# Attention rebuilt on rows by DMA and heads in the array's halves, with one pair of PSUM banks for the first pass and two pairs for the second

### What is the reference?

```python
def ffn(x):                                    # 512 -> 1792 -> 512
    nx = x * rsqrt(mean(x * x) + 1e-5) * ln_w
    return (silu(nx @ gate_w.T) * (nx @ up_w.T)) @ down_w.T

def attn(x):
    q, k, v = split(clip(x @ w_qkv.T, -8, 8))
    q, k = layer_norm(q) * q_w + q_b, layer_norm(k) * k_w + k_b    # over all 512, then 32 heads of 16
    s = q @ k.T / 4 + slope[head] * (key - query)                  # ALiBi
    p = softmax(where(key <= query, s, -inf))
    return (p @ v) @ w_out.T

x = x + 0.5 * ffn(layernorm(x))
x = x + attn(layernorm(x))
x = x + 0.5 * ffn(layernorm(x))
```

### What was edited?

Query, key weights are reordered on the host so that dimension comes first, and each normed q and k tile is turned once by TensorE (`turn_qk`, between the q, k, v products), split by ScalarE and VectorE into high and low parts, and kept. The contraction rows of four heads at a time go by DMA from there into a ring of row tiles (`load_rows`), two heads above each other: partitions 0 and 64 onwards. The stacks, the fills, the zeroed `k_t` and the copies out of PSUM are gone. Both passes are matmuls of 52 or 54 rows whose `tile_position` is one half of the array; the two heads of a pair write two banks. A group has 5 units of each pass, each a pair of full banks. The causal mask is written into both banks by bf16 matmuls ahead of the products, in both passes; VectorE then reduces two banks by one or two plain maximum operations. The first pass has one pair of banks (0 and 1), the second two pairs (2 to 5). The maxima are turned by TensorE and go to the row tiles by DMA (`load_max`). The keep-warm matmuls of the first steps are gone, and the loop has 18 steps.

```diff
+PARTS = 3
+SCORE_ROWS = PARTS * HD + 4
+SHIFTED_ROWS = SCORE_ROWS + 2
+HALF = 64
+MAX_UNITS = [[(3, 0, 0)], [(3, 1, 0)], [(2, 0, 0), (0, 0, 384)], [(2, 1, 0), (0, 1, 384)], [(1, 0, 0), (1, 1, 256)]]
+EXP_UNITS = [[(0, 0, 0)], [(0, 1, 0)], [(3, 0, 0), (1, 0, 128)], [(3, 1, 0), (1, 1, 128)], [(2, 0, 0), (2, 1, 256)]]
+NU = 5
+MAX_DIAGONAL = [(3,), (3,), (2, 3), (2, 3), (1, 3)]
+EXP_DIAGONAL = [(0,), (0,), (0, 1), (0, 1), (0, 2)]
+PROBS = 4
...
+        def unit_bank(m):
+            return 0
+        def exp_bank(idx):
+            return EXPB + 2 * (idx % 2)
...
+            def load_rows(e):
+                b, d, slot = e // 4, e % 4, e % RING
+                sp.wait_ge(qk_lo_ready, TILES * (b + 1))
+                if e == 0:
+                    sp.wait_ge(con_copied, 16 * 2)
+                elif e < RING:
+                    sp.wait_ge(qkv_done, 3 * TILES)
+                else:
+                    sp.wait_ge(b_filled, NU * (2 * (e - RING) + 2))
+                for s in range(2):
+                    for tiles, j, order in ((q_rows, 0, (0, 1, 0)), (k_rows, 1, (0, 0, 1))):
+                        for part in range(PARTS):
+                            source = (qkt_hi, qkt_lo)[order[part]][b][j]
+                            sp.dma_start(tiles[slot][HALF * s + HD * part:HALF * s + HD * part + HD, :, :].bitcast(F32),
+                                         source[2 * d + s:P:8, :, :].bitcast(F32)).then_inc(rows_loaded[slot], 16)
+                    at = HALF * s + PARTS * HD
+                    sp.dma_start(q_rows[slot][at:at + 4, :, :].bitcast(F32),
+                                 con_q_rows[d, s]).then_inc(rows_loaded[slot], 16)
+                    sp.dma_start(k_rows[slot][at:at + 6, :, :].bitcast(F32),
+                                 con_k_rows[d, s]).then_inc(rows_loaded[slot], 16)
+            def load_max(G):
+                sp.wait_ge(max_taken, G + 1)
+                for s in range(2):
+                    for part in range(2):
+                        row = HALF * s + SCORE_ROWS + part
+                        first = 2 * QT * (2 * s + part)
+                        sp.dma_start(q_rows[(G // 2) % RING][row:row + 1, 2 * (G % 2):2 * (G % 2) + 2, :].bitcast(F32),
+                                     max_rows[first:first + 2 * QT, G % 2, :]).then_inc(max_loaded[G % 2], 16)
...
+            def qk_high(t, j):
+                act.wait_ge(qk_turned, 2 * t + j + 1)
+                nc.scalar.activation(qkt_hi[t // QT][j][:, :, t % QT * P:(t % QT + 1) * P],
+                                     ps[:, PV + j, :].rearrange("p (k n) -> p k n", k=KC),
+                                     ACT.Copy).then_inc(qk_hi_ready, 1)
...
+            def qk_low(t, j):
+                b, at = t // QT, slice(t % QT * P, (t % QT + 1) * P)
+                dve.wait_ge(qk_hi_ready, 2 * t + j + 1)
+                nc.vector.tensor_tensor(qkt_lo[b][j][:, :, at], ps[:, PV + j, :].rearrange("p (k n) -> p k n", k=KC),
+                                        qkt_hi[b][j][:, :, at].bitcast(F32), ALU.subtract).then_inc(qk_lo_ready, 1)
...
             def take_max(G, n):
                 m = unit_no["A", G, n]
-                qt, heads = a_unit(n)
-                width = P * (qt + 1)
+                banks = ps[:, unit_bank(m):unit_bank(m) + 2, :]
+                dst = row_max[:, G % 2]
                 dve.wait_ge(a_filled, m + 1)
-                for e, hh in enumerate(heads):
-                    taken = maxima_taken(G, n) - len(heads) + e
-                    if taken >= 2:
-                        dve.wait_ge(a_emptied, taken - 1)
-                    nc.vector.tensor_tensor_reduce(
-                        out=y[:, taken % 2, 0:width], in0=ps[:, m % 2, e * width:(e + 1) * width],
-                        in1=mask[:, S - width:S], scale=1.0, scalar=MASKED, op0=ALU.add, op1=ALU.max,
-                        accum_out=row_max[:, G % 2, qt, hh:hh + 1]).then_inc(a_emptied, 1)
-            def shift(G):
-                sq = stack_q[:, G % 3]
-                m = row_max[:, G % 2]
-                dve.wait_ge(a_emptied, maxima_taken(G, A_UNITS - 1))
-                dve.wait_ge(t_filled, fill_no["QA", 1, G] + 1)
-                link(nc.vector.tensor_copy(sq[:, :, :, 4], m))
-                nc.vector.tensor_tensor(sq[:, :, :, 5], m, sq[:, :, :, 4].bitcast(F32),
-                                        ALU.subtract).then_inc(shift_ready, 1)
...
+                if n < 2:
+                    last = nc.vector.tensor_reduce(dst[:, :, n, 3], banks, AXIS.X, ALU.max)
+                elif n < 4:
+                    nc.vector.tensor_reduce(dst[:, :, n - 2, 2], banks[:, :, 0:3 * P], AXIS.X, ALU.max)
+                    last = nc.vector.tensor_reduce(dst[:, :, n - 2, 0], banks[:, :, 3 * P:S], AXIS.X, ALU.max)
+                else:
+                    last = nc.vector.tensor_reduce(dst[:, :, :, 1], banks.rearrange("p s (j n) -> p s j n", j=2),
+                                                   AXIS.X, ALU.max)
+                last.then_inc(a_emptied, 1)
+            def split_max(G):
+                m = row_max[:, G % 2].rearrange("p s j t -> p s (j t)")
+                parts = max_parts[:, G % 2]
+                dve.wait_ge(a_emptied, NU * (G + 1))
+                if G >= 2:
+                    dve.wait_ge(max_turned, G - 1)
+                link(nc.vector.tensor_copy(parts[:, :, 0, :], m))
+                nc.vector.tensor_tensor(parts[:, :, 1, :], m, parts[:, :, 0, :].bitcast(F32),
+                                        ALU.subtract).then_inc(max_ready, 1)
...
+            def turn_qk(t, j):
+                n = 2 * t + j
+                pe.wait_ge(qk_normed, n + 1)
+                if t >= 1:
+                    pe.wait_ge(qk_lo_ready, n - 1)
+                else:
+                    pe.wait_ge(xt_ready, 2 * TILES - 1 + j)
+                for k in range(KC):
+                    last = nc.tensor.transpose(ps[:, PV + j, k * P:(k + 1) * P],
+                                               y[:, (2 * TILES + n) % YS, k * P:(k + 1) * P], ident[:, :])
+                last.then_inc(qk_turned, 1)
...
+            def turn_max(G):
+                pe.wait_ge(max_ready, G + 1)
+                turn_bank_free(("max", G))
+                nc.tensor.transpose(ps[0:32, TB, 0:P],
+                                    max_parts[:, G % 2].bitcast(F32).rearrange("p s a n -> p (s a n)"),
+                                    ident[:, :]).then_inc(max_turned, 1)
...
             def unit_bank_free(m):
-                if m >= 2:
-                    kind, i, j = unit_at[m - 2]
+                if m >= 1:
+                    kind, i, j = unit_at[m - 1]
                     if kind == "A":
-                        pe.wait_ge(a_emptied, maxima_taken(i, j))
+                        pe.wait_ge(a_emptied, NU * i + j + 1)
                     else:
                         pe.wait_ge(x_updated, FFN_UPDATES + QT * i + j + 1)
+                else:
+                    pe.wait_ge(q_var_ready, 2 * (TILES - 1))
...
+            def mask_banks(first, blocks, stationary, moving):
+                step = blocks[-1] - blocks[0] or 1
+                for s in range(2):
+                    at = ps[:, first + s, :].rearrange("p (t n) -> p t n", n=P)[:, blocks[0]:blocks[-1] + 1:step, :]
+                    nc.tensor.matmul(at, stationary[:, :], moving[:, :].unsqueeze(1).broadcast_to([P, len(blocks), P]),
+                                     start=True, stop=False, skip_group_check=True)
+            def mask_a(G, n):
+                m = unit_no["A", G, n]
+                unit_bank_free(m)
+                mask_banks(unit_bank(m), MAX_DIAGONAL[n], ident_bf, mask)
+            def mask_b(G, n):
+                idx = NU * G + n
+                if idx < 2:
+                    pe.wait_ge(q_var_ready, 2 * TILES)
+                    pe.wait_ge(qkv_clipped, TILES)
+                else:
+                    pe.wait_ge(exp_done, idx - 1)
+                mask_banks(exp_bank(idx), EXP_DIAGONAL[n], mask, ident_bf)
             def pass_a(G, n):
                 m = unit_no["A", G, n]
-                qt, heads = a_unit(n)
-                width = P * (qt + 1)
-                if n in (0, 2):
-                    pe.wait_ge(t_emptied, emptied_after["QA", n // 2, G])
-                unit_bank_free(m)
-                nc.tensor.matmul(ps[:, m % 2, 0:len(heads) * width].rearrange("p (h n) -> p h n", n=width),
-                                 qa_t[:, G % 2, heads[0] // 2, qt * P:(qt + 1) * P],
-                                 k_t[:, G % 4, heads[0]:heads[-1] + 1, 0:width],
-                                 start=True, stop=True).then_inc(a_filled, 1)
+                if G % 2 == 0 and n == 0:
+                    e = G // 2
+                    pe.wait_ge(rows_loaded[e % RING], 16 * 16 * (e // RING + 1))
+                for qt, j, col in MAX_UNITS[n]:
+                    width = P * (qt + 1)
+                    for s in range(2):
```

(150 more changed lines are left out.)

452 lines of the change are left out of this document (191 added, 261 removed).

### Where does the old version spend its time?

The page is one execution under the profiler, slowest core; times in us unless marked ns, Lnnn a source line. Parts: engine busy times, 40 slices in busy tenths (PEclk is TensorE's granted clock), DMA queues, the critical chain, the costliest instruction groups (busy, mean ns, idle before and its releaser), DMA issues.

```text
span 815.0 us, 11270 instructions
## 1 busy us (share of the span) xinstructions
PE 789.0 (97%) x4236; PEld 605.4 (74%) x4236; DVE 369.3 (45%) x1005; ACT 246.1 (30%) x378; POOL 305.4 (37%) x349
## 2 busy tenths in 40 slices
PE   3999999999999999999999999998999999999998
PEld 2788888888887788566666666665888888888886
DVE  6422111122255888887777757774631211132111
ACT  4421210121101000367667636767422110011200
POOL 5475530165376225653131303004355540055500
PEclk9999999999999999999999999999999999999999
DMA  6122200031122200010000000001022210012011
GB/s 206 39 78 78 91 27 0 1 104 54 63 84 72 91 1 1 0 41 2 1 2 1 1 1 2 1 1 37 4 74 69 78 64 14 1 64 66 14 44 60
DMA packets 12582, 33.23 MB, mean 41 GB/s; under 512 B 1392, under 2 KB 1392, under 8 KB 12528
## 3 DMA queue, kind: packets, MB, share of 16 engines
q1 hardware_dynamic: 12528, 32.51, 12.1%
HBM read 30.41 MB, written 2.10 MB: 40 GB/s over the span
## 4 chain that ended last, share of the span: by engine, by line
PE 90%; DVE 3%; ACT 2%; issue 2%; POOL 2%; DMA 1%; SPq 0%; ACTq 0%; DVEq 0%
PE ps L998 21%; PE ps L996 21%; PE ps L997 21%; PE ps L1116 5%; PE ps L1173 5%; PE ps L1187 5%; PE ps L1210 5%; PE ps L1192 2%; PE ps L1155 1%; DMA x<-x_in 1%; PE ps L1162 1%; PE ps L1156 1%; PE ps L1015 1%; PE ps L1125 1%; POOL k_t L557 1%
## 5 line engine op out<-in xcount | busy, mean ns | idle before, releaser
L998 PE MATMUL ps<-xt_lo,gu_hi 128*128 128x512 f32 x448 | 176.5, 394 | 0.0
L996 PE MATMUL ps<-xt_hi,gu_hi 128*128 128x512 f32 x448 | 176.1, 393 | 0.2 <-issue 0.2
L997 PE MATMUL ps<-xt_hi,gu_lo 128*128 128x512 f32 x448 | 175.5, 392 | 0.0
L818 DVE TENSOR_TENSOR act_f<-ps,silu_g 128x512 f32<-128x512 f32 x56 | 38.7, 691 | 228.1 <-PE ps L998 136.2
L487 POOL TENSOR_TENSOR act_lo<-act_f,act_hi 128x512 fp32r<-128x512 f32 x56 | 72.5, 1294 | 177.0 <-ACT act_hi L609 176.5
L891 DVE CUSTOM_DVE_ANT_0 y<-ps,mask 128x128 f32<-128x128 f32 (+3 forms) x256 | 113.6, 488 | 47.7 <-PE ps L1173 46.3
L599 ACT ACTIVATE silu_g<-ps 128x512 f32<-128x512 f32 x56 | 33.5, 598 | 302.6 <-PE ps L998 302.5
L996 PEld LDWEIGHTS ps<-xt_hi,gu_hi 128*128 128x128 f32 x448 | 84.1, 188 | 19.6 <-issue 1.2
L997 PEld LDWEIGHTS ps<-xt_hi,gu_lo 128*128 128x128 f32 x448 | 84.1, 188 | 19.2
L998 PEld LDWEIGHTS ps<-xt_lo,gu_hi 128*128 128x128 f32 x448 | 84.1, 188 | 18.5
L996 PE MATMUL ps<-wd_hi,act_hi 128*128 128x512 f32 x224 | 87.7, 391 | 0.0
(11 more groups left out here) (105 smaller groups left out, 1104.6 us busy)
## 6 DMA issues: line engine op xcount, KB each, us to landing
raw<-w_gu SPq DMA_DIRECT2D x28, 512.0 KB, 3.2
raw<-w_down SPq DMA_DIRECT2D x28, 256.0 KB, 2.6
raw<-w_qkv SPq DMA_DIRECT2D x6, 512.0 KB, 3.3
x<-x_in SPq DMA_DIRECT2D x8, 256.0 KB, 7.5
out<-x SPq DMA_DIRECT2D x8, 256.0 KB, 2.0
raw<-w_out SPq DMA_DIRECT2D x2, 512.0 KB, 5.1
cq<-con_q SPq DMA_DIRECT2D x1, 384.0 KB, 5.5
ck<-con_k SPq DMA_DIRECT2D x1, 384.0 KB, 6.1
```

Of the source, the lines that this page charges most:

```text
L818: nc.vector.tensor_tensor(act_fs[f][:, n % 2, :], ps[:, 2 + n % 2, :], silu_gs[f][:, n % 2, :], ALU.mult).then_inc(act_f_ready, 1)
L996: nc.tensor.matmul(dst, w[0], v[0], start=first, stop=False)
L997: nc.tensor.matmul(dst, w[1], v[0], start=False, stop=False)
L998: return nc.tensor.matmul(dst, w[0], v[1], start=False, stop=last)
```

### What were the times without the change?

| | |
|---|---|
| time, median of 3 | 816.66 us |
| span of the profiled execution | 815.0 us |
| TensorE matmul busy | 789.0 us (97%) |
| VectorE busy | 369.3 us (45%) |
| ScalarE busy | 246.1 us (30%) |
| GpSimd busy | 305.4 us (37%) |
| granted TensorE clock | 0.9 or more of full speed in all 40 slices, 1.00 in every stretch |
| chain that ended last | TensorE 90% |

### What was predicted before the run?

TensorE was taken to bound attention before, and the chain of TensorE's front part and VectorE's reduction to set the step after. Steps -13, start +10, last steps -3 sum to -6 us: 811 us, range 790 to 834.

### Did it help?

The edit cost 0.96% of the run time.

The changed kernel takes 825.3 us (median of 4 runs, 824.4 to 826.9) against 817.4 us before: a ratio of 1.0096, 95% interval 1.0078 to 1.0114. It is slower by 1%, where 811 us was forecast. The profiled execution, the longest of the four, took 826.9 us, with a span of 825.1 us.

A forecast was written before the change was run, and what follows sets the result against it.

The forecast's parts named there:

- The start: Before the first full step: begun at about 362 us instead of about 352 us, 10 us lost.
- The last steps: End of the loop: the last steps give back about 3 us.
- The step of the first pass: Main loop: TensorE's front part and VectorE's reduction alternate; five links make 12 us against 13.0, 14 full steps gain about 13 us.
- The front part: TensorE's mask matmuls and products in a first-pass link: 1.0 us for units of two products, 1.3 us for units of four.
- Maxima and rows by DMA have a step or more of slack: Transfers in the loop: maxima and rows sent by DMA were said to have a step or more to spare.
- The 16 turns: q, k, v stage: 16 turns of 0.6 us put into a gapless row of matmuls, 10 us.
- the lower clock as a risk: Thin first steps: a lower granted clock would push towards slower; no size of its own given.
- The strongest way to the other side: First pass's link takes 2.7 us as half-array weight loads and signals add up: step 13.5 us, time 831 us; slower overall 0.38.

### Why was the prediction wrong?

The forecast was 811 us, a gain of 6 us; the kernel took 825.3 us, a loss of 8 us. Its reading of the step was right in kind. The steps that it left free of waits were not free.

**The cause of the slower time.** Between the two profiled executions lie 10.1 us. The rebuilt steps gain 20.3 us: 14 full steps at 11.55 instead of 13.0 us. Four things take more than that. Three steps in which TensorE waits for transfers take 11.5 us more than that. The start costs 9.7 us, as forecast. Projections that wait for each other cost 6.9 us in two places (4.1 and 2.8 us). The last steps cost 2.3 us. So the late transfers, with the lower clock that goes with them, are the largest of the terms that were not forecast, the projections the next. With the projections waiting only for their own bank the kernel took 819.9 us; with the maxima issued by GpSimd and no longer by SyncE, which issues the rows, it took 821.6 us; with both, and an edit at the end that left its gap as it was, 812.3 us, 0.6% below the kernel before. So the loss comes from these waits and what goes with them, and not from the rebuilt passes.

**Why a short wait cost so much.** In the three long steps TensorE's waits for transfers are 2.25, 0.24 and 1.53 us, 4.0 us in all. The other 7.5 us fall in the same steps without such a wait, at a lower clock: over these steps the granted clock averages 0.56, 0.87 and 0.78, and over each of the other eleven full steps it is 1.00. The clock lengthens a step by itself: with the third row load issued later, behind the first maxima, the first of the three had no wait and still took 15.5 us, at a mean clock of 0.56. That the waits bring the clock down is argued from their standing together in the last two of the three; no run shows it alone.

**The step of the first pass: right, a little too long.** The prediction took one pair of banks for a chain of mask, product and maximum, 2 x 2.2 + 3 x 2.5 = 12 us a step. Measured were 2.15 us for units of two products and 2.44 us for units of four, and 11.55 us a step; the 14 steps gained 20.3 us, where the prediction put about 13 (its 12 us a step would make 14). The front part was sized 0.1 to 0.2 us too long: 0.87 and 1.09 us were measured where 1.0 and 1.3 us stood. That the pair sets it was tried: with two pairs for the first pass and one for the second, the step fell to 10.93 us, with the exponential as its wait. That kernel took 828.8 us all the same, since the transfers and the last two steps did not follow.

**"Maxima and rows by DMA have a step or more of slack": the step that failed.** The slack was counted with nothing ahead of the transfer. By the trace, maxima turned and copied are due at the second pass 12.4 us later at the start and 9.7 us later in the loop; in the three long steps they took 14.8, 10.1 and 11.7 us. SyncE issues the rows of two groups as 16 issues of mostly 0.3 to 0.6 us, 1.7 MB, and the maxima go behind them. At the start two such loads are in flight: the transfer engines are 1.02 busy from 340 to 350 us, and the first maxima, issued from 351.7 us, land at 364.4 us. Ahead of the last of the three late transfers a weight piece of 512 KB for the second FFN goes too, at 452.71 us. A queue of their own did not let the maxima pass: at the start they landed at 363.5 us, after the last row, and in the loop, too, only when the rows were done. The last long step fell from 15.4 to 11.7 us all the same: SyncE, free of the maxima, began that row load 2.7 us earlier in its step, and it was done in time. With the maxima kept on SyncE and the third row load issued behind the first of them, the second pass began at 361.7 us without a wait. Here a transfer of 4 KB took as long as what was in flight before it.

**The projections: not in the sum.** The change lets a unit of the first pass wait for the unit just before it, because both use the one pair. The projections count as units and use the same function, though they alternate between two banks. So each waits 1.17 us for VectorE, at a pitch of 4.6 instead of 3.2 us. The diff shows this line; the prediction read it for the passes and not for the projections.

**The start: right in sum, by luck.** Forecast were 10 us lost, measured 9.7 us, but two wrong parts cancel. The 16 turns put between the q, k, v products were priced at 0.6 us each, the length of their records, 10 us in all; in the trace the next product starts 0.36 us after a turn (328.60 to 328.96 us), and the products end at 332.0 us, some 5 us later than before. The first two steps then took 13.0 us each, not 11 (the prediction's own chain makes 12): the granted clock stood at 0.50 from 340 to 370 us, the lower of its levels, 1.2 GHz, while TensorE was busy for about half of the time. The kernel before had keep-warm products in its first steps and a clock of 0.9 or more throughout; the change took them out. With the third row load issued later, ten small products behind each unit of the first two steps brought the second step from 13.0 to 11.5 us and the median from 824.4 to 818.9 us. The prediction had named the lower clock as a risk, with no price.

**The last steps: -3 us forecast, +2.3 us measured.** The -3 us had no row behind it. TensorE stands 4.14 us in the first step without a first pass, waiting for the first norm of the second FFN. In the trace GpSimd makes the low part of a weight piece first, 1.26 us from 555.7 us, and the inverse root behind it at 557.0 us, though its variance was ready at 553.4 us. Whether another order there gives the 4 us back was not shown.

**The strongest way to the other side** was said to be a link of 2.7 us that makes steps of 13.5 us. The time came out at that height, 831 us there and 825.3 us here, but not that way: in the changed kernel, apart from the step that holds the projections, no full step without a wait for transfers took over 11.6 us.

### What carries over to other kernels?

When work moves from an engine to transfers, price the small transfer that the next step waits for behind the large ones that are in flight by then, at the start above all, where several loads are issued at once; a queue of its own did not free it here, issuing the large ones earlier or behind it did. When a step gets longer, compare the wait with the whole of the loss, and look at the granted clock for the rest. When the rule for a buffer changes, follow every user of that rule, those off the main loop too. A gain per step is worth its sum only if the step stays bound by what was made shorter.

### What did the hardware show?

- Two products of 52 rows in the array's halves, 512 columns each, take 0.50 us together, from 438.13 us, and the next pair starts 0.34 us after them; two of 128 rows and 512 columns took 0.71 us in the kernel before (453.59 us), and the next group started 0.64 us after them. The halves do overlap. The Trainium skill, "TensorE: Matmul & The Clock Gate", section "Part 3: Packing small matmuls — row/col tiling", states that products in different row groups run at the same time; the trace agrees.
- Rows that go from 16 partitions to 16 partitions in pieces of 128 KB move at 123 to 139 GB/s while the transfer engines are about fully busy (357 to 362 us, in the kernel whose third row load was issued behind the first maxima).
- With ten small bf16 products behind each unit of the first two steps, the granted clock stayed at 0.50 from 340 to 350 us, the lower level, though TensorE was busy for 9.43 of the 10 us; from 350 to 360 us it was 0.92.
- Over the changed kernel and the six variants of it, each full step from the third on that holds no projections and took 13 us or more (16 steps) had a mean granted clock of 0.50 to 0.89; each of the other 75, of 10.9 to 12.1 us, had 1.00.
